# A masked attention stage: two items' banks become one, the spread logarithms get a third, and long helper instructions are cut in pieces

## The chip, the cores and the metric

The program runs on one core of a Trainium2 chip. The metric is the device time of one execution in microseconds. The kernel before has a median of 4720.53 us over 3 runs (4719.66 to 4724.81). The core has TensorE (PE, matrix products and transposes, which write only to the eight PSUM banks), VectorE (DVE), ScalarE (ACT), GpSimd (POOL) and SyncE, whose queue issues the transfers (SP). Each engine takes its own instructions strictly in order; they wait for one another by semaphores.

## The reference

A decoder of six blocks, each followed by a sum with its input and a layer norm, on x of 8 batches x 512 tokens x 256 features. The change touches the fourth block alone (`L1_attn`, stage 3 counting from 0):

```python
g = (x @ Wg.T + bg) ; v = (x @ Wv.T + bv)            # split in 16 heads of 16
dot = jnp.einsum('bhid,bhjd->bhij', g, g)
nrm = jnp.linalg.norm(g, axis=-1)
corr = dot / (nrm[..., :, None] * nrm[..., None, :] + 1e-08)
corr = corr * m                                       # m: j <= i and j >= i - 128
corr = (corr + 1.0) / 2.0
denom = jnp.mean(corr, axis=3) + 0.5
gene_fitness = 1.0 / (denom * jnp.sum(1.0 / denom, axis=2, keepdims=True))
attn = softmax(corr * gene_fitness[..., None] * m + (1.0 - m) * NEG)
out = (attn @ v) @ Wo.T + bo
```

## The kernel before

Stage 3 (`windowed_attention`) works through 8 batches. One batch is an iteration of 32 positions; a position s stands for a pair of heads p = s // 4 and a block of 128 query tokens qt = s % 4. The four engines walk the same 32 positions, each with its own lag, and iterations 1 to 6 are one hardware loop.

The division by the two norms is done through a tanh: each token's half logarithm is a bias on ScalarE, and the key tokens' half logarithms must be *spread* over all 128 partitions, one row per head. `log_norms` does that on TensorE: for each head a product of 128x128 with 128x512 into an own bank (`LB`, two banks, one for each head of the pair), both at the start of the pair's first position (L2163 in the profile). `tanh` on ScalarE reads them (L2342), GpSimd masks (L2565, L2569), VectorE multiplies with the dot products and sums (`corrs`, L2449), GpSimd masks again, ScalarE takes exponentials (L2355), TensorE turns them (`transposes`, L2186) into one bank (`TB`), ScalarE or VectorE copies that out (`copy_probsT`, L2300 and L2302), TensorE multiplies with the values (L2199).

The dot products (`dots`, L2171) go to two banks `S`, and those of position s wait until `corrs` of position s - 1 has read them. On TensorE a position is, in this order: `log_norms` (every fourth), the dot products of s - 1, the products with the values, the *items*, and the transposes of s - 11.

An item is a piece of other work that needs a bank for a moment, placed by the table `AT`: t0, t1 turn the next batch's tokens (L2207), g0, g1, v0, v1 project them (L2218), E0 to E3 turn the unit vectors (L2227), s0 to s7 sum over partitions (L2234), o0, o1 are the output projection (L2242). Items share the two banks `J` in turn: the product of an item waits (`wait_bank`) until the item *two* places before it has been read out. Who reads it out: ACT L2320 (t0), DVE L2410 (t1), DVE L2414 (g), ACT L2325 (v), ACT L2310 (E0, E2), DVE L2312 (E1, E3), DVE L2464 (s), DVE L2479 (o).

Beside these, once a batch: POOL squares g (L2560), DVE sums the squares over each head (L2419) and takes a floor (L2421), ACT takes logarithm and exponential (L2329, L2331), DVE makes inverse lengths and unit vectors (L2425 to L2439). POOL multiplies the result with the inverse sums (`normalise`, L2593, two of 128x512 at position 8 and two at 23, for the batch before) and adds the output bias to the residual (`pool_bias`, L183, 128x1024, at position 30). DVE finishes the layer norm (L2485, L2489, L215). The inverse sums travel through DRAM: SP L2093, L2095, DVE L2473, SP L2100, and eight transfers L2107.

## Time and profile before

| | value |
|---|---|
| median of 3 runs | 4720.53 us |
| the profiled execution | 4734.59 us, its span 4732.8 us |
| mean granted TensorE clock | 0.931 of full speed |
| stage 3 in the span | about 2520 to 3329 us |
| one loop iteration of stage 3 | 89.2 to 95.8 us |

The page of the profile gives shares over the whole program, of which this stage is a sixth; what matters is read inside it, from the timeline of one iteration. In timeline rows the first column is the start in us from the span's start, the second the time that the row's instructions cover, then engine, line, operation, what is written and read, the count, and in brackets how long the engine sat idle before and what ended it.

### The profile page before, as it was taken

To read this page: it belongs to the slowest core of one execution; us is meant where nothing else is said; L and a number is where in the kernel's file an instruction comes from. 1 tells how busy PE (TensorE), PEld (TensorE's weight loads), DVE (VectorE), ACT (ScalarE), POOL (GpSimd) and SP (SyncE) were. 2 spreads that over 40 slices of the span, in tenths; PEclk is the share of its full clock that TensorE was granted. 3 is DMA by queue.
4 is the path that set the end of the run, shared out by engine and by line. 5 is a ranking of instruction groups with operands and counts; after the bars stand their busy time and mean duration, and the time that the engine had idled before them with its cause. 6 is when DMAs were issued, how large, how long until landed. Compare 5 with 4: busy or idle time off the path is not lost. (4 is left out here: it accounts for less than half of the span.)

```text
span 4732.8 us, 72083 instructions
## 1 busy us (share of the span) xinstructions
PE 4142.7 (88%) x20364; PEld 2477.9 (52%) x20364; DVE 2388.6 (50%) x6374; ACT 1764.6 (37%) x4341; POOL 1207.4 (26%) x2195
## 2 busy tenths in 40 slices
PE   7888888888898896877877999997799999699998
PEld 4555554553444445666664555554333333477877
DVE  4444444554554555645543566564476664434333
ACT  4333334443443441111113666665255555211111
POOL 2222223332232232422323556554000000000000
PEclk9999999999999997888987899897699998899999
DMA  1000000001000000000001010001544341000000
GB/s 62 14 14 14 14 5 9 14 10 61 24 26 17 25 17 32 14 27 13 13 22 39 20 37 23 28 28 29 167 107 115 98 123 42 30 27 13 21 19 14
DMA packets 132763, 168.68 MB, mean 36 GB/s; under 512 B 20852, under 2 KB 95348, under 8 KB 131700
## 3 DMA queue, kind: packets, MB, share of 16 engines
q1 hardware_dynamic: 132600, 166.92, 12.0%
q8 instruction: 51, 0.84, 0.1%
q14 instruction: 112, 0.92, 0.1%
HBM read 114.91 MB, written 51.38 MB: 35 GB/s over the span
## 5 line engine op out<-in xcount | busy, mean ns | idle before, releaser
L344 POOL TENSOR_SCALAR arena<-arena 128x512 f32<-128x512 f32 (+3 forms) x800 | 467.2, 586 | 1318.9 <-DVE arena L456 1254.5
L435 ACT ACTIVATE arena<-bank,arena 128x512 f32<-128x512 f32 (+3 forms) x768 | 440.2, 579 | 284.7 <-DVE arena L452 280.9
L452 DVE TENSOR_REDUCE arena<-bank 128x1 f32<-128x512 f32 (+3 forms) x768 | 415.9, 547 | 227.6 <-PE bank L379 138.4
L388 PE MATMUL bank<-consts,arena 128*128 128x128 f32 x2304 | 390.0, 288 | 134.9 <-DVE arena L425 100.5
L1309 DVE TENSOR_REDUCE arena<-bank 128x1 f32<-128x512 f32 x512 | 339.9, 688 | 208.1 <-PE bank L1082 202.7
L227 POOL TENSOR_TENSOR small<-small,consts 128x4 f32<-128x4 f32 x48 | 48.8, 1017 | 1455.4 <-DVE small L207 1442.5
L388 PEld LDWEIGHTS bank<-consts,arena 128*128 128x128 f32 x2304 | 248.6, 142 | 304.9 <-POOL arena L344 165.1
L1236 ACT ACTIVATE arena<-bank 128x512 f32<-128x512 f32 x512 | 295.8, 597 | 288.8 <-PE bank L1093 274.8
L375 PE MATMUL bank<-arena 64*128 64x512 f32 (+3 forms) x1536 | 361.1, 537 | 9.5 <-ACT arena L435 7.6
L1498 PE MATMUL bank<-experts_parts 128*128 128x512 f32 x1440 | 354.0, 396 | 15.0 <-DVE experts_parts L1620 14.4
L156 ACT ACTIVATE arena<-bank 128x512 f32<-128x512 f32 (+1 forms) x152 | 90.8, 597 | 723.2 <-PE bank L126 318.1
L423 ACT ACTIVATE arena<-bank 128x512 f32<-128x512 f32 (+3 forms) x384 | 187.7, 489 | 342.0 <-PE bank L388 341.7
L1498 PEld LDWEIGHTS bank<-experts_parts 128*128 128x128 f32 x1440 | 273.3, 191 | 77.3 <-issue 14.5
L398 PE MATMUL bank<-arena 128*64 128x512 f32 (+3 forms) x1536 | 273.8, 499 | 15.2 <-DVE arena L425 13.5
L1732 PE MATMUL bank<-arena_parts 128*128 128x512 f32 x1152 | 279.3, 405 | 6.9 <-DVE weights_even L1884 6.9
L157 DVE TENSOR_SCALAR arena<-bank 128x512 f32<-128x512 f32 (+1 forms) x152 | 104.9, 690 | 353.3 <-PE bank L126 328.5
L194 DVE TENSOR_TENSOR hbuf<-bank,residual 128x256 f32<-128x256 f32 x128 | 54.4, 425 | 425.1 <-PE bank L176 425.1
L2342 ACT ACTIVATE arena<-bank,arena 128x256 f32<-128x256 f32 (+1 forms) x512 | 201.2, 453 | 162.8 <-PE bank L2163 162.8
L1093 PE MATMUL bank<-arena_parts 50*128 50x512 f32 x512 | 240.8, 499 | 22.6 <-ACT arena L1236 17.5
L1082 PE MATMUL bank<-arena_parts 48*128 48x512 f32 x512 | 246.0, 518 | 15.5 <-DMA arena_parts<-l1x_k_rows 12.3
L2449 DVE SCALAR_TENSOR_TENSOR weights_odd<-arena,bank 128x256 f32<-128x256 f32 (+1 forms) x512 | 177.7, 384 | 156.9 <-PE bank L2171 143.3
L1732 PEld LDWEIGHTS bank<-arena_parts 128*128 128x128 f32 x1152 | 225.4, 197 | 57.8 <-DVE weights_even L1884 10.1
(259 smaller groups left out, 7348.9 us busy)
## 6 DMA issues: line engine op xcount, KB each, us to landing
tokens_after<-result SPq DMA_DIRECT2D x40, 512.0 KB, 3.2
tokens<-tokens_after SPq DMA_DIRECT2D x40, 512.0 KB, 3.9
residual<-tokens_after SPq DMA_DIRECT2D x40, 512.0 KB, 3.9
l1x_q_rows<-arena_parts SPq DMA_DIRECT2D x24, 512.0 KB, 3.8
l1x_k_rows<-arena_parts SPq DMA_DIRECT2D x24, 512.0 KB, 3.8
arena_parts<-l1x_q_rows SPq DMA_DIRECT2D x64, 192.0 KB, 4.5
arena_parts<-l1x_k_rows SPq DMA_DIRECT2D x64, 192.0 KB, 5.0
arena<-l1a_inverse_rows SPq DMA_DIRECT2D x128, 64.0 KB, 2.0
```

Source lines behind the costliest of these rows:

```text
L344: nc.gpsimd.tensor_scalar(pr, pr, A.rinv[:, u:u + 1], 1.0, ALU.mult, ALU.mult).then_inc(A.probs_ready, 1)
L375: last = nc.tensor.matmul(S[:, 0:nk], A.query(pair, j, qt), A.keys(pair, j)[:, 0:nk], start=True, stop=not A.causal)
L388: last = nc.tensor.transpose(A.TB[u % 2][:, k * P:(k + 1) * P], A.probs[:, u % P_SLOTS, k * P:(k + 1) * P], A.ident)
L398: last = nc.tensor.matmul(A.Z[pair % 2][64 * j:64 * j + 64, c0:T], A.value(pair, j, k), A.probsT[:, pair % 2, j, k, c0:T], start=(k == 0), ...
L435: nc.scalar.activation(A.probs[:, u % P_SLOTS, 0:nk], A.S[u % PAIR_BANKS][:, 0:nk], ACT.Exp, bias=A.negmax[:, u:u + 1], accum_out=A.sums[: ...
L452: nc.vector.tensor_reduce(A.negmax[:, u:u + 1], A.S[u % PAIR_BANKS][:, 0:nk], AX, ALU.max, negate=True).then_inc(A.negmax_ready, 1)
L1082: nc.tensor.matmul(S[turn_of(UNITS * g + i)], q_stack[rows, tile, qt * P:(qt + 1) * P], k_stack[rows, tile, :], start=True, stop=True).the ...
L1093: nc.tensor.matmul(ST[n % 2], k_stack[rows, tile, k * P:(k + 1) * P], q_stack[rows, tile, :], start=True, stop=True).then_inc(stT_ready, 1)
L1236: nc.scalar.activation(probsT[:, turn_of(n // G), i % G, :], ST[n % 2], ACT.Exp, scale=d ** -0.5).then_inc(exp_done, 1)
L1309: nc.vector.tensor_reduce(negmax[g % 2][:, qt, column:column + 1], S[turn_of(n)], AX, ALU.max, negate=True).then_inc(max_done, 1)
L1498: last = nc.tensor.matmul(bank, wa, xa, start=(n == 0), stop=(n == len(parts) - 1))
L1732: last = nc.tensor.matmul(banks[m % RING][:], xa, wa, start=(n == 0), stop=(n == len(parts) - 1))
```

## The change

Four things, all in stage 3.

1. The spread logarithms get a third bank, taken from the items, and go round the three by heads. `log_norms` now makes one head: the odd head of a pair at the pair's first position, the even head of the *next* pair one position earlier, ahead of that position's transposes. `tanh` waits for each head by itself and signals each head.
2. The items have one bank. An item waits until the item just *before* it has been read out. The table `AT` is as it was.
3. Long instructions are cut: the squares (positions 5 and 7), the sums of squares (8 and 9), the unit vectors (12 and 13), `normalise` in eight pieces of 128x256 (positions 8, 9, 10, 12 and 21 to 24), the bias in four pieces of 128x256.
4. The bias moves from position 30 to 14, 16, 18 and 20 of the next iteration, and the second `invert` from 20 to 19.

```diff
--- before.py
+++ after.py
@@ windowed_attention: banks and the item list @@
-                S, LB, TB, Z, J = [banks[0][:], banks[1][:]], [banks[2][:], banks[3][:]], banks[4][:], banks[5][:], [banks[6][:], banks[7][:]]
+                S, LB, TB, Z, J = [banks[0][:], banks[1][:]], [banks[2][:], banks[3][:], banks[7][:]], banks[4][:], banks[5][:], banks[6][:]
...
+                def lb_bank(h):
+
+                    return 1 if h == 15 else h % 3
...
-                BEFORE = {key: order[n - 2] for n, key in enumerate(order) if n >= 2}
+                BEFORE = {key: order[n - 1] for n, key in enumerate(order) if n >= 1}
...
-                    return J[NUMBER[b if isinstance(b, int) else 1, name] % 2]
+                    return J
@@ TensorE @@
-                        def log_norms(b, p):
-
-                            if p % 2 == 0:
-                                e, n = (0, p // 4 + 1) if p // 2 % 2 == 0 else (1, p // 4 + 1)
-                                pe.wait_ge(eT_copied[e], b * 2 + n)
-                            wait_positive(pe, tanh_done, b * STEPS + QT * p)
-                            for j in range(2):
-                                nc.tensor.matmul(LB[j], w["l1a_pick"][:, 2 * (p % 2) + j, :], eT[:, p // 2, :], start=True, stop=True).then_inc(lb_ready, 1)
+                        def log_norms(b, h):
+
+                            gr = h // 4
+                            if h % 4 == 0:
+                                pe.wait_ge(eT_copied[gr % 2], b * 2 + gr // 2 + 1)
+                            user = {15: 13, 0: -4, 1: -1, 2: -2}.get(h, h - 3)
+                            wait_positive(pe, tanh_done, 2 * (b * STEPS + 4 * (user // 2) + QT) - 1 + user % 2)
+                            nc.tensor.matmul(LB[lb_bank(h)], w["l1a_pick"][:, h % 4, :], eT[:, gr, :], start=True, stop=True).then_inc(lb_ready, 1)
...
-                            pe.wait_ge(z_normed, b * G)
+                            pe.wait_ge(z_normed, b * 2 * G)
...
                         def iteration(b):
                             for s in range(STEPS):
                                 if s % QT == 0 and present(b, s):
-                                    log_norms(b, s // QT)
+                                    log_norms(b, s // QT * 2 + 1)
...
                                 for name in AT.get(s, []):
                                     if exists(b, name):
                                         item(b, name)
+                                if s % QT == QT - 1 and s < STEPS - 1 and present(b, s):
+                                    log_norms(b, s // QT * 2 + 2)
+                                if s == STEPS - 1 and exists(b, "t0"):
+                                    log_norms(b + 1, 0)
                                 if present(b, s - TURN_LAG):
                                     transposes(b, s - TURN_LAG)
@@ ScalarE, tanh @@
-                            act.wait_ge(lb_ready, b * 16 + 2 * p + 2)
...
                             for j in range(2):
                                 h = 2 * p + j
-                                last = nc.scalar.activation(tanhs[:, (2 * s + j) % TANHS, c0:2 * P], LB[j][:, (qt - 1) * P + c0:(qt + 1) * P], ACT.Tanh,
-                                                            bias=half_ln[:, qt, h:h + 1])
-                            last.then_inc(tanh_done, 1)
+                                act.wait_ge(lb_ready, b * 16 + 2 * p + j + 1)
+                                nc.scalar.activation(tanhs[:, (2 * s + j) % TANHS, c0:2 * P], LB[lb_bank(h)][:, (qt - 1) * P + c0:(qt + 1) * P], ACT.Tanh,
+                                                     bias=half_ln[:, qt, h:h + 1]).then_inc(tanh_done, 1)
@@ VectorE @@
-                        def lengths(b):
-                            dve.wait_ge(squared, b + 1)
-                            nc.vector.tensor_reduce(norm2, square.rearrange("p t (h c) -> p (t h) c", c=d), AX, ALU.add).then_inc(norm2_ready, 1)
-                            dve.wait_ge(norm2_ready, b + 1)
+                        def lengths(b, c):
+                            dve.wait_ge(squared, b * 2 + c + 1)
+                            nc.vector.tensor_reduce(norm2[:, 2 * c * H:2 * (c + 1) * H], square[:, 2 * c:2 * c + 2, :].rearrange("p t (h c) -> p (t h) c", c=d),
+                                                    AX, ALU.add).then_inc(norm2_ready, 1)
+                            if c == 0:
+                                return
+                            dve.wait_ge(norm2_ready, b * 2 + 2)
                             nc.vector.tensor_scalar(norm2, norm2, 1e-36, None, ALU.max).then_inc(floor_ready, 1)
...
-                                    if s == 9:
-                                        lengths(b + 1)
+                                    if s in (8, 9):
+                                        lengths(b + 1, s - 8)
                                     if s == 12:
-                                        units(b + 1)
+                                        inverse_lengths(b + 1)
+                                    if s in (12, 13):
+                                        units(b + 1, s - 12)
...
-                                    if s == 20:
+                                    if s == 19:
                                         invert(b - 1, 1)
@@ GpSimd @@
-                        def normalise(b, c):
-                            pool.wait_ge(inverse_loaded[c], b * 128 + 128)
-                            for gr in (2 * c, 2 * c + 1):
-                                apart(pool, L.passed["pool"])
-                                nc.gpsimd.tensor_tensor(inverse[:, gr, :], z_raw[:, gr, :], inverse[:, gr, :], ALU.mult).then_inc(z_normed, 1)
+                        def normalise(b, n):
+
+                            gr, cols = n // 2, slice(n % 2 * 2 * P, n % 2 * 2 * P + 2 * P)
+                            pool.wait_ge(inverse_loaded[gr // 2], b * 128 + 128)
+                            apart(pool, L.passed["pool"])
+                            nc.gpsimd.tensor_tensor(inverse[:, gr, cols], z_raw[:, gr, cols], inverse[:, gr, cols], ALU.mult).then_inc(z_normed, 1)
+
+                        def bias_residual(b, t):
+                            pool.wait_ge(L.residual_loaded, b * 16 + 16)
...
+                            nc.gpsimd.tensor_tensor(L.residual[:, t, :], L.residual[:, t, :], w["l1a_bo"], ALU.add).then_inc(L.residual_biased, 1)
...
-                                    if s == 7:
-                                        squares(b + 1)
+                                    if s in (5, 7):
+                                        squares(b + 1, (s - 5) // 2)
...
-                                    if s == 8:
-                                        normalise(b - 1, 0)
-                                    if s == 23:
-                                        normalise(b - 1, 1)
+                                    if s in (8, 9, 10, 12):
+                                        normalise(b - 1, (8, 9, 10, 12).index(s))
+                                    if s in (21, 22, 23, 24):
+                                        normalise(b - 1, s - 17)
...
-                                if present(b, 0) and s == 30:
-                                    if isinstance(b, int) and b == 0:
-                                        pool.wait_ge(bias_made, 1)
-                                    pool_bias(nc, pool, L, b)
-
-                        squares(0)
+                                if present(b, -1) and s in (14, 16, 18, 20):
+                                    bias_residual(b - 1, (s - 14) // 2)
```

TensorE around the start of a pair of heads, positions 7 and 8 of the loop, before (L2171 dot products, L2186 transposes, L2163 the spread logarithms, L2199 values):

```order
L2171 MATMUL bank<-arena 128x256 x2
L2175 REGISTER_ALU
L50 REGISTER_ALU
L2186 MATMUL bank<-consts,arena 128x128 x2
L50 REGISTER_ALU
L2163 MATMUL bank<-arena,weights_odd 128x512 x2
L50 REGISTER_ALU
L2171 MATMUL bank<-arena 128x256 x2
L2199 MATMUL bank<-arena 32x128 x4
```

The same place after (the lines are L2175, L2190, L2167 and L2203 now):

```order
L2175 MATMUL bank<-arena 128x256 x2
L2164 REGISTER_ALU
L2167 MATMUL bank<-arena,weights_odd 128x512
L2179 REGISTER_ALU
L50 REGISTER_ALU
L2190 MATMUL bank<-consts,arena 128x128 x2
L50 ISA
L2167 MATMUL bank<-arena,weights_odd 128x512
L50 REGISTER_ALU
L2175 MATMUL bank<-arena 128x256 x2
L2203 MATMUL bank<-arena 32x128 x4
```

One of the two products has moved across the transposes; their number is the same.

VectorE at positions 9 and 10 before (L2302 copy out of the transposes' bank, L2457 and L2459 denominators, L2419 and L2421 the lengths, L2449 `corrs`):

```order
L2302 COPY arena<-bank 128x2x256
L2457 TENSOR_SCALAR arena<-arena 128x8
L2458 REGISTER_ALU
L2459 RECIPROCAL arena<-arena 128x8
L2418 REGISTER_ALU
L2419 TENSOR_REDUCE arena<-arena 128x64
L2421 TENSOR_SCALAR arena<-arena 128x64
L2444 REGISTER_ALU
L50 REGISTER_ALU
L2448 REGISTER_ALU
L2449 SCALAR_TENSOR_TENSOR weights_odd,arena<-arena,bank 128x128
```

After, from the end of position 8 on (L2311, L2472, L2427, L2464 in the roles of L2302, L2457, L2419, L2449):

```order
L2311 COPY arena<-bank 128x2x128
L2426 ISA
L2427 TENSOR_REDUCE arena<-arena 128x32
L2459 REGISTER_ALU
L2463 REGISTER_ALU
L2464 SCALAR_TENSOR_TENSOR weights_odd,arena<-arena,bank 128x256
L2463 REGISTER_ALU
L2464 SCALAR_TENSOR_TENSOR weights_odd,arena<-arena,bank 128x256
L2303 REGISTER_ALU
L2311 COPY arena<-bank 128x2x256
L2472 TENSOR_SCALAR arena<-arena 128x8
L2473 REGISTER_ALU
```

Half of the sum of squares now stands one position earlier, ahead of position 9's `corrs`; the other half and the floor stay where the whole was.

## Rows read from the trace of the kernel before

**Rows 1.** Windows of loop iterations; after the busy times: clock, DMA share, GB/s.
```profile
2637.20:2727.10 89.90, 81.84 (x510) 47.17 (x504) 55.76 (x220) 59.80 (x154) 55.07 (x130) 0.94 0.10 30
...
2821.80:2911.30 89.50, 83.26 (x508) 47.65 (x504) 55.71 (x220) 58.94 (x152) 53.15 (x125) 0.92 0.10 30
...
3000.50:3096.30 95.80, 88.53 (x508) 50.27 (x504) 55.85 (x220) 59.23 (x152) 54.47 (x129) 0.88 0.09 28
```
**Rows 2.** What PE waited for in 2637 to 3096 us: total, times, longest.
```profile
PE bank L2171 <- DVE weights_odd L2449: 24.3, 24, 2.5
PE bank L2186 <- DVE arena L2302: 8.0, 25, 0.5
PE bank L2163 <- ACT arena L2342: 1.5, 5, 0.3
```
**Rows 3.** Timeline, PE: item t1, position 1.
```profile
2823.25 0.65 PE L2207 MATMUL bank<-consts,tokens 128*128 128x128 f32 x4
```
**Rows 4.** Timeline, ACT: position 1, its copy and the reading out of t0.
```profile
2822.93 0.60 ACT L2300 ACTIVATE arena<-bank 128x512 f32<-128x512 f32 x1 [2.47 <-PE bank L2186]
...
2824.62 0.62 ACT L2320 ACTIVATE xT<-bank 128x512 f32<-128x512 f32 x1
```
**Rows 5.** Timeline, PE then DVE: item g1 and the reading out of E3.
```profile
2833.53 1.99 PE L2218 MATMUL bank<-weights_odd,xT 128*128 128x256 f32 x8
...
2834.38 0.69 DVE L2312 COPY arena<-bank 128x512 f32<-128x512 f32 x1
```
**Rows 6.** Timeline, PE then DVE: item s4 and the reading out of E1.
```profile
2880.56 0.39 PE L2234 MATMUL bank<-arena 128*128 128x8 f32 x2
...
2880.08 0.68 DVE L2312 COPY arena<-bank 128x512 f32<-128x512 f32 x1
```
**Rows 7.** Timeline, POOL positions 21 to 24, then PE's o0.
```profile
2879.61 0.41 POOL L2565 TENSOR_SCALAR_AFFINE_SELECT arena<-arena 128x256 f32<-128x256 f32 x1 [1.18 <-ACT arena L2342]
...
2883.89 2.50 POOL L2593 TENSOR_TENSOR arena<-arena 128x512 f32<-128x512 f32 x2
...
2886.45 3.72 PE L2242 MATMUL bank<-weights_odd,arena 128*128 128x256 f32 x16
```
**Rows 8.** Timeline around position 9: DVE, POOL, then PE.
```profile
2844.11 1.20 DVE L2419 TENSOR_REDUCE arena<-arena 128x64 f32<-128x1024 f32 x1
2845.34 1.10 DVE L2421 TENSOR_SCALAR arena<-arena 128x64 f32<-128x64 f32 x1
...
2843.90 2.49 POOL L2593 TENSOR_TENSOR arena<-arena 128x512 f32<-128x512 f32 x2
...
2846.91 1.22 PE L2171 MATMUL bank<-arena 16*128 16x256 f32 x4 [2.52 <-DVE weights_odd L2449]
```
**Rows 9.** Lines L2421 and L2468: shortest, median, longest ns.
```profile
L2421 DVE TENSOR_SCALAR arena<-arena x8: 195/1101/1105, 2536.5 to 3124.4; 128x64 f32<-128x64 f32 x8
L2468 DVE SCALAR_TENSOR_TENSOR arena<-arena x64: 166/168/1703, 2565.3 to 3279.9; 128x8 f32<-128x8 f32 x64
```
**Rows 10.** Timeline around position 31: POOL, DVE, PE.
```profile
2815.65 2.35 POOL L183 TENSOR_TENSOR residual<-residual,weights_odd 128x1024 f32<-128x1024 f32 x1
2816.54 1.48 DVE L2468 SCALAR_TENSOR_TENSOR arena<-arena 128x8 f32<-128x8 f32 x1
2817.95 1.79 DVE L215 TENSOR_SCALAR result<-hbuf,small 128x256 f32<-128x256 f32 x4
...
2820.81 0.70 PE L2171 MATMUL bank<-arena 16*128 16x256 f32 x4 [1.98 <-DVE weights_odd L2449]
```
**Rows 11.** Windows of three short stretches: columns as in rows 1.
```profile
2847.00:2854.00 7.00, 7.00 (x27) 3.52 (x28) 3.91 (x17) 4.79 (x11) 3.78 (x11) 0.50 0.00 0
2729.00:2738.00 9.00, 9.00 (x37) 5.69 (x36) 4.02 (x16) 5.19 (x14) 4.11 (x11) 0.50 0.20 62
2818.00:2821.00 3.00, 1.02 (x4) 0.19 (x5) 2.75 (x10) 1.42 (x4) 2.08 (x6) 1.00 0.03 9
```
**Rows 12.** Timeline, DVE: the reading out of the last o0.
```profile
3316.49 0.69 DVE L2479 TENSOR_TENSOR hbuf<-bank,residual 128x512 f32<-128x512 f32 x1 [16.20 <-PE bank L2242]
```

44 lines of the change are left out of this document (28 added, 16 removed).

## The prediction

> **What bounds the kernel now.** I read the windows of the loop iterations first, since the page averages over six stages. An iteration takes 89 to 96 us, PE is busy in 82 to 89 of them, DVE in 56, ACT in 59, POOL in 55 [rows 1]. So PE, which works in order, sets the pace, and the other three have a third of the time free. The list of what PE waited for comes next: over five iterations 24.3 us for `corrs` (L2449), 8.0 us for the copies out of the transposes' bank (L2302) and 1.5 us for ScalarE at the spread logarithms [rows 2]. That is 33.8 / 5 = 6.8 us of an iteration, all that earlier logarithms, more banks or shorter helper instructions can give back directly. The third reading is the granted clock: three iterations show 0.94, 0.92 and 0.88 [rows 1], so 5.4, 7.2 and 11.5 us of them (time times one minus clock), 8.0 on average, went to stretches at 1.2 instead of 2.4 GHz. Last comes the timeline of one iteration, for each place that the change touches.
>
> What follows from a PE that hardly waits: a bank for the items taken away is paid by PE at once, while a third bank for the logarithms helps only where PE waits for them, which is 1.5 us in five iterations.
>
> **The item bank, a cost.** Each item now waits for the reading out of the one before. For each I compare, in the timeline before, when the item starts and when its forerunner has been read out; both move together, since the reading out hangs on transposes or products that PE issued just before.
> - t1 starts at 2823.25 [rows 3]. t0 is read out by ACT at position 1, behind a copy, a pair of tanh and a copy of z: 2824.62 + 0.62 = 2825.24 [rows 4]. PE would stand 2.0 us. Behind the waiting t1 stand the transposes of that position, and behind them DVE's and ACT's copies.
> - g1 starts at 2833.53, E3 is read out by DVE until 2834.38 + 0.69 = 2835.07: 1.55 us [rows 5].
> - s4 starts at 2880.56, E1 is read out until 2880.76: 0.2 us [rows 6]. Of this size, 0.15 to 0.3 us, are seven places in all (s7, g0, s0, v0, v1, s4, s5); the other items find the bank free. 7 x 0.2 = 1.4 us.
> - o0 waits for all pieces of `normalise`. The 12 masks of positions 21 to 23 take 2879.61 to 2883.89, 0.36 us each, and two products of 128x512 take 2.50 until 2886.39, right ahead of o0 at 2886.45 [rows 7]. After, three masks of position 24 (1.1 us) stand ahead of the last piece: o0 is 1.0 us late, less some 0.1 because PE itself comes later. 0.9 us.
>
> Sum per iteration 2.0 + 1.55 + 1.4 + 0.9 = 5.85 us, seven times (t, g, v in batches 0 to 6, s7 and o in 1 to 7): 41 us. Before the loop five items in a row each wait for a reading out of 0.69 [rows 12], 3.5 us, of which the halved squares give back about 1.5: +2. After it o1 waits for the reading out of o0: +0.7. Cost 44 us. Bounds: if the waits fall into others that are there anyway, 20 us; if each also delays the next helper, 55.
>
> **The pieces, a gain.** At position 9 DVE does the sum of squares (1.20) and the floor (1.10) ahead of `corrs`, and PE stands 2.52 us [rows 8]. The floor takes 0.195 at its shortest, 1.10 in the median [rows 9]; it ends with POOL's pair of 2.49. After, half of the sum stands where DVE waits for the logarithms' products anyway, and POOL does one piece there: 2.3 - (0.6 + 0.2) = 1.5 us less, six times: 9 us. At position 31 L2468 takes 1.48 instead of 0.17 beside POOL's bias of 2.35, ahead of 1.79 for the layer norm, and PE stands 1.98 us [rows 9, 10]. With the bias gone from there the gap loses 1.3 us; the timeline shows four such gaps in the loop, two smaller and one after it: 8 us. The unit vectors in halves and the bias's new places lie beside ScalarE's and PE's work, where POOL has 35 us free in an iteration: nothing, and at most 3 us either way if they stretch a DVE instruction as at position 31. The earlier second `invert` moves the inverse sums ahead of position 21 by about as much as `normalise` moves: nothing.
>
> The page "GPSIMD Engine Reference", section "1. Specifications", of the Trainium skill says that GpSimd shares its SBUF interfaces with VectorE and contends with some of its instructions. By that rule the stretched floor comes from POOL's pair beside it, and this trace agrees (1.10 against 0.195 us).
>
> **The logarithms, a small gain.** The products are as many and as long as before. ACT waits for them, but DVE does not wait for ACT's tanh in the loop, so their earlier half shortens nothing but PE's own waits: 0.3 us an iteration for ACT, and some 0.1 at the pair of transposes behind them. 7 x 0.4 = 3 us. The split leaves the same work between two dot products, so the other waits of L2186 and L2171 stay. Bounds 0 and 7 x 1.9 = 13 (all waits of the first and second kind other than the two long gaps).
>
> **Sum.** 44 - 9 - 8 - 3 = +24 us on the profiled execution's 4734.6 us. That one lies 14 us above the median, so the change is added to the median: 4720.5 + 24 = 4744.5.
>
> **The clock, both ways.** In each loop iteration there is a stretch at half clock from the gap of position 9 on (2847 to 2854 at 0.50), and one iteration has one from t1's place on (2729 to 2738 at 0.50); yet a gap of 1.98 behind a logarithm product went by at 1.00 [rows 11]. Ten us at half clock cost 5. If the shorter gap ends the stretch at position 9, 7 x 5 = 35 us come back. If the new stand of 2.0 us at t1, among short products, brings one to the five iterations that now have none there, 5 x 5 = 25 us are lost. I put the two against each other and take 0: the gap of 9 only shrinks to 1.0, and t1's is new.
>
> The page "TensorE: Matmul & The Clock Gate" of the Trainium skill, section "A second HAM failure mode: psum-queue depth-cycling", tells of a kernel whose TensorE idles briefly between groups of products as it goes round its banks, and whose clock swings between its two levels for it. By that rule the item bank's waits cost clock too, which is the second rival below; no row of before has those waits.
>
> **Rivals.**
> 1. Faster. PE's long gap of position 9 is what drops the clock, and without it the stretch stays at 2.4 GHz. For it: the stretch is there in every loop iteration, and so is the gap. Against it: the timeline shows half clock in the last positions of two iterations behind gaps below 0.5 us only, and the bank costs more than both gaps together. Time: 4744.5 - 35 = 4710, lower still where the waits at the bank are covered (4690). It decides if more than about four of the seven stretches go.
> 2. Slower by more. Waits of 2.0 us at t1 and 1.55 at g1 bring stretches at half clock: 4744.5 + 25 = 4770. For it: rows 11, second row. Against it: rows 11, third row.
> 3. No difference. The added waits and the freed ones come out even, because t1 and g1 stand for less than I read, the readers having caught up: 20 - 20, 4720 to 4729. Against it: both readings out are held by transposes that PE issues itself.
> 4. The change does less than it says: the third bank goes unused because ACT is too late for the odd head. Then the 3 us are missing: 4747, inside the forecast.
>
> **How the numbers follow.** Forecast (with 4) 0.42, its own range 4730 to 4760; rival 2 0.16; rival 3 0.16; rival 1 0.26. The measurement tells from no change what is over 0.2%, 9.4 us. Slower 0.57 (4730 and above), same 0.17 (4711 to 4730), faster 0.26. Range 4697 to 4774: it takes in most of rivals 1 and 2 and leaves out some 0.2.
>
> **What would show it.** In the profile after, PE waits at L2211 (t1) for ACT's reading out for about 2 us and at the projection (g1) for DVE for 1.5 in each iteration; o0 waits for the last piece of `normalise`; the floor takes 0.2 and its gap falls from 2.5 to about 1; the gaps of position 31 fall below 1. The list of PE's waits grows from 6.8 to about 10 us an iteration. I am wrong if the waits at t1 and g1 are under 0.5 us, if the granted clock in the loop moves by more than 0.03, or if PE's waits for `corrs` fall to near nothing.

## The result, and the profile after

The changed kernel takes 4820.67 us (median of 4 runs, 4820.22 to 4822.63) against 4722.67 us for the kernel before, run beside it. The ratio is 1.0196, with a 95% interval of 1.0171 to 1.0221: 98 us slower in the medians, where 24 were forecast, and above the forecast's upper end of 4774. The profiled execution after has a time of 4820.77 us, a span of 4818.9 us and a mean clock of 0.918; before it was 4734.59, 4732.8 and 0.931. I account for the difference of the two spans, 86.1 us.

I cut both traces at the first transpose of the tokens (t0) of each iteration, and at the first product of the next stage, and compare the stretches.

| stretch | before, us | after, us | difference |
|---|---|---|---|
| up to the first t0 (code that the change leaves alone) | 2524.1 | 2534.5 | +10.4 |
| before the loop: items of batch 0 | 25.8 | 37.9 | +12.2 |
| iteration 0 | 87.4 | 79.4 | -8.0 |
| iterations 1 to 5 | 459.1 | 516.3 | +57.2 |
| iterations 6 and 7 and the drain | 238.5 | 264.2 | +25.6 |
| after the stage, to the end | 1398.0 | 1386.7 | -11.3 |

The first and the last row are code that the change leaves alone, and scatter: the sixteen kernels below have the same code up to the first t0 and reach it between 2520 and 2536 us, and the last stretch takes 1387 to 1404 us in them. The stage itself, the four rows between them, is 87.0 us longer, and the fourth row is most of it. The windows of iterations 1 to 5 of the kernel after, with the columns of [rows 1]:

```profile
2651.80:2752.01 100.21, 87.22 (x508) 50.66 (x504) 53.85 (x222) 60.32 (x153) 56.70 (x138) 0.90 0.10 29
2752.01:2853.78 101.77, 89.46 (x509) 52.25 (x505) 56.82 (x222) 60.05 (x152) 55.88 (x135) 0.87 0.09 27
2853.78:2966.19 112.41, 103.24 (x508) 58.07 (x505) 56.45 (x222) 60.28 (x152) 55.59 (x135) 0.74 0.08 25
...
sum 516.27, PE 459.10 PEld 264.62 DVE 280.74 ACT 300.72 POOL 279.66; mean PE 91.82 PEld 52.92 DVE 56.15 ACT 60.14 POOL 55.93
```

And the sum of the same five iterations of the kernel before:

```profile
sum 459.08, PE 423.33 PEld 242.85 DVE 278.79 ACT 296.68 POOL 270.92; mean PE 84.67 PEld 48.57 DVE 55.76 ACT 59.34 POOL 54.18
```

TensorE runs the same 508 matrix instructions an iteration in both, but is busy for 91.8 us instead of 84.7: 35.8 us more in five iterations, which is the clock alone. Its idle time is total minus busy, 57.2 against 35.7 us: 21.4 us more. 35.8 + 21.4 = 57.2. So in these iterations the mechanism of the sum (waits) is two fifths of the loss, and the clock, which the sum priced at nothing, is three fifths. Over the whole stage busy time grows by 57.5 us and idle time by 29.5. The sign does not hold everywhere: iteration 0 is 8.0 us shorter, with 10.2 us less of busy time and a granted clock of 0.87 instead of 0.77.

What TensorE waited for in the kernel after, 2652 to 3168 us (total, times, longest; compare [rows 2]):

```profile
PE bank L2175 <- DVE weights_odd L2464: 24.2, 29, 2.6
PE bank L2211 <- ACT xT L2329: 9.4, 5, 2.0
PE bank L2222 <- DVE arena L2321: 7.7, 5, 1.5
PE bank L2190 <- DVE arena L2311: 5.7, 15, 0.5
PE bank L2246 <- POOL arena L2615: 5.2, 5, 1.3
PE bank L2238 <- DVE arena L2321: 1.4, 5, 0.3
PE bank L2222 <- DVE arena L2479: 1.0, 3, 0.3
PE bank L2238 <- DVE hbuf L2494: 0.9, 5, 0.2
PE bank L2238 <- DVE arena L2422: 0.7, 4, 0.2
```

The second, third and fifth rows are the stands at t1, g1 and o0, each once in an iteration: 1.9, 1.5 and 1.0 us. The first row did not shrink, though it lost its longest entry of position 9. The timeline of the kernel after shows why: first position 9 of an iteration (the answer to [rows 8]), then the turn of the loop (the answer to [rows 10]).

```profile
2683.55 0.70 PE L2175 MATMUL bank<-arena 16*128 16x256 f32 x4 [1.05 <-DVE weights_odd L2464]
...
2848.56 0.17 DVE L2483 SCALAR_TENSOR_TENSOR arena<-arena 128x8 f32<-128x8 f32 x1
2848.65 1.69 DVE L215 TENSOR_SCALAR result<-hbuf,small 128x256 f32<-128x256 f32 x4
2851.97 0.42 DVE L2464 SCALAR_TENSOR_TENSOR weights_odd<-arena,bank 128x256 f32<-128x256 f32 x1 [1.63 <-ACT arena L2363]
...
2852.79 0.70 PE L2175 MATMUL bank<-arena 16*128 16x256 f32 x4 [2.50 <-DVE weights_odd L2464]
```

Position 9 went from 2.52 to 1.05 us as forecast. At the turn the stretched instruction is back at 0.17 us, and yet TensorE waits 2.50 us there: VectorE now stands idle for 1.63 us ahead of `corrs`. The row names ScalarE's exponentials (L2363), but the last of them ended at 2851.49, half a microsecond before `corrs` began, and the exponentials that this `corrs` waits for in the code are older ones; at two of the five turns (1.92 and 1.73 us) the row names no releaser. In the kernel before that idleness was 0.25 us (timeline, VectorE at the turn):

```profile
2819.99 0.42 DVE L2449 SCALAR_TENSOR_TENSOR weights_odd<-arena,bank 128x256 f32<-128x256 f32 x1 [0.25 <-issue]
```

Last, the clock from t0 on, in a window of the kernel after that holds the stand at t1, and then in windows of the kernel before at the start of two iterations:

```profile
2753.00:2766.00 13.00, 11.34 (x45) 7.32 (x44) 4.33 (x18) 5.92 (x15) 4.13 (x11) 0.50 0.15 43
```
```profile
2821.80:2836.00 14.20, 14.15 (x98) 9.43 (x94) 9.08 (x38) 10.56 (x28) 7.98 (x22) 1.00 0.29 89
2911.30:2925.00 13.70, 13.65 (x94) 9.08 (x90) 9.15 (x38) 10.85 (x29) 8.28 (x24) 1.00 0.28 89
```

In 13 us, 1.7 of them the stand, TensorE gets through 45 matrix instructions at 1.2 GHz, where it did 98 and 94 in 14 us at 2.4 GHz. The stand at t1 isn't always what the half clock begins with. Three more windows of the kernel after: ahead of t1's stand in this same iteration, then ahead of it and behind it in the fourth.

```profile
2752.50:2754.00 1.50, 1.50 (x10) 1.04 (x8) 0.40 (x4) 0.53 (x2) 0.00 (x0) 0.55 0.00 0
2966.19:2970.00 3.81, 1.84 (x19) 1.49 (x16) 1.40 (x10) 2.68 (x7) 1.52 (x5) 1.00 0.00 0
2971.50:2976.50 5.00, 5.00 (x23) 3.02 (x22) 3.13 (x13) 1.74 (x5) 2.19 (x6) 0.50 0.37 108
```

In the first of the two iterations the clock was already down before the stand began at 2754.2, behind the gap of 2.53 us at the turn of the loop; in the other it fell behind the stand. So it is in three of the five iterations (the first, fourth and fifth) that the clock falls behind t1's stand, and in two that it is down before it.

### The profile page after: what moved, and what is told of

Its sections match the earlier page's. It is cut to its first block and busy times, and to the rows that moved or that the text cites. A ratio compares the mean times of both kernels' runs of the same rounds, so it can differ in the third digit from the quotient of the medians.

```text
span 4818.9 us, 72505 instructions
## 1 busy us (share of the span) xinstructions
PE 4200.3 (87%) x20364; PEld 2510.9 (52%) x20364; DVE 2387.6 (50%) x6390; ACT 1770.3 (37%) x4341; POOL 1217.7 (25%) x2259
## 5 line engine op out<-in xcount | busy, mean ns | idle before, releaser
L2464 DVE SCALAR_TENSOR_TENSOR weights_odd<-arena,bank 128x256 f32<-128x256 f32 (+1 forms) x512 | 177.3, 383 | 143.1 <-PE bank L2175 113.2
```

## The experiments

Each kernel is given with its edit, what was expected, and what was measured. The ratio is to the kernel before, run on the same chip beside it; its median was 4719.0, 4738.2, 4731.9, 4728.3 and 4727.5 us in the five groups of runs, so the ratios are to be compared, not the times. The first two rows are the runs of the result. The columns on the loop come from one profiled execution each (that of the kernel before lies 14 us above its first median): the mean of iterations 1 to 5, and TensorE's busy and idle time in it.

| kernel | median | ratio, 95% interval | iteration | busy | idle |
|---|---|---|---|---|---|
| before | 4722.7 | 1 | 91.8 | 84.7 | 7.2 |
| after | 4820.7 | 1.0196, 1.0171 to 1.0221 | 103.3 | 91.8 | 11.4 |
| one_item_bank | 4817.2 | 1.0197, 1.0170 to 1.0224 | 106.5 | 94.2 | 12.3 |
| t1_waits | 4799.7 | 1.0168, 1.0137 to 1.0198 | 101.1 | 92.1 | 9.1 |
| banks_alone | 4813.7 | 1.0203, 1.0175 to 1.0232 | 102.7 | 91.3 | 11.4 |
| pieces_alone | 4751.9 | 1.0070, 1.0053 to 1.0087 | 96.7 | 89.0 | 7.7 |
| t1_filled | 4750.1 | 1.0051, 1.0023 to 1.0079 | 94.1 | 86.7 | 7.4 |
| after_early | 4801.1 | 1.0156, 1.0124 to 1.0187 | 99.2 | 89.9 | 9.3 |
| bias_moved | 4740.6 | 1.0004, 0.9985 to 1.0023 | 91.8 | 84.7 | 7.1 |
| front_pieces | 4711.4 | 0.9964, 0.9930 to 0.9999 | 88.9 | 81.5 | 7.5 |
| after_filled | 4794.1 | 1.0141, 1.0096 to 1.0185 | 103.0 | 94.8 | 8.2 |
| front_filled | 4774.2 | 1.0080, 1.0051 to 1.0110 | 96.7 | 91.1 | 5.5 |
| back_pieces | 4761.4 | 1.0057, 1.0033 to 1.0082 | 98.0 | 90.1 | 7.9 |
| after_prologue | 4798.4 | 1.0137, 1.0108 to 1.0166 | 101.8 | 91.5 | 10.3 |
| after_filled_half | 4785.9 | 1.0107, 1.0071 to 1.0143 | 100.5 | 92.9 | 7.6 |
| front_filled_half | 4723.0 | 0.9990, 0.9969 to 1.0012 | 91.5 | 86.2 | 5.3 |
| lengths_halved | 4715.1 | 0.9961, 0.9940 to 0.9981 | 88.9 | 81.5 | 7.4 |
| after_mended | 4778.4 | 1.0093, 1.0057 to 1.0129 | 101.0 | 92.3 | 8.7 |

### Which part: the bank, the logarithms or the pieces

**one_item_bank**: the kernel before with the items in one bank, the other bank unused.

```diff
-                BEFORE = {key: order[n - 2] for n, key in enumerate(order) if n >= 2}
+                BEFORE = {key: order[n - 1] for n, key in enumerate(order) if n >= 1}
...
-                    return J[NUMBER[b if isinstance(b, int) else 1, name] % 2]
+                    return J[0]
```

> The kernel before with one item bank in place of two, nothing else (one bank lies idle). Theory A (the item bank is the loss, and most of it is clock): the waits at t1, g1 and the small ones appear as in the changed kernel, about 5 us an iteration, half-clock time grows by 5 us or more of lost time an iteration, and with 10 us before the loop the time is 4780 to 4815. Theory B (the losses come from the split logarithms and the pieces): the bank costs its waits alone, 41 + 3 us at most, 4750 to 4768, with a granted clock in the loop within 0.02 of before. Theory C (unchanged stages and code placement): under 4740.

**t1_waits**: the kernel before with all its banks; only t1 waits for t0 to be read out.

```diff
                             pe.wait_ge(L.tokens_loaded, b * 16 + 32)
+                            if k == 1:
+                                pe.wait_ge(xT_copied[0], b + 2)
```

> The kernel before, two item banks, with one wait more: t1 waits until t0 has been read out. It prices one stand of 2.0 us in each iteration by itself. If a stand costs only its own length: 7 x 2.0 = 14 us, 4730 to 4738. If it also brings a stretch at half clock behind it: 30 to 50 us, 4750 to 4770, and the granted clock of the loop falls by 0.03 or more.

**banks_alone**: parts 1 and 2 of the change without 3 and 4. **pieces_alone**: parts 3 and 4 without 1 and 2.

> The changed kernel without the pieces and moves: one item bank, three banks for the logarithms by heads. Against one_item_bank it gives what the third bank and the split logarithms are worth by themselves: by my working 3 us faster than that one, 0 to 13. Theory A: 4775 to 4815. If splitting the logarithms costs clock (dense work spread thinner), it is slower than one_item_bank by 10 us or more.

> The changed kernel with its banks and logarithms as before: only the pieces, the moved bias and the earlier invert. Theory A: they help or are neutral, 4695 to 4722, the gap of position 9 falls from 2.5 to about 1 us. The gap at the loop's turn tells two causes apart: if VectorE's turn of the loop costs it 1.6 to 1.9 us that the bias beside it used to hide, the gap stays at 2.0 to 2.5 us here too and VectorE shows idle time ahead of its first instruction of the new turn; if that idle time came with the banks, it is below 0.5 us. Theory B: slower than before by 10 us or more.

The one bank alone gives the whole loss (1.0197 against 1.0196). The third bank for the logarithms adds nothing to it that these intervals tell from zero. The pieces are no gain of 17 us, as the sum had them, but a loss of 0.5 to 0.9%. And a single stand of 2 us at t1, which is 13 us for seven batches by its length, costs 1.4 to 2.0%, some 80 us: more than either case of its expectation. Its list of waits and its sum of five iterations:

```profile
PE bank L2209 <- ACT xT L2322: 9.3, 5, 2.0
```
```profile
sum 505.58, PE 460.24 PEld 263.11 DVE 279.10 ACT 296.24 POOL 270.04; mean PE 92.05 PEld 52.62 DVE 55.82 ACT 59.25 POOL 54.01
```

Idle time rose by 1.9 us an iteration, as the stand is long; busy time by 7.4.

### Is it the idle engine that costs the clock

**t1_filled**: as t1_waits, but TensorE computes through the stand.

```diff
                             wait_bank(pe, b, f"t{k}")
+                            if k == 1:
+                                for _ in range(4):
+                                    nc.tensor.matmul(bank_of(b, "t1"), w["l1a_pick"][:, 0, :], w["l1a_pick"].rearrange("p a b -> p (a b)"), start=True, stop=True)
+                                pe.wait_ge(xT_copied[0], b + 2)
```

> The kernel before, in which t1 waits for the reading out of t0 as in t1_waits (4799.7 us there), but PE does four useless products of 128x128 by 128x512 (about 0.47 us each, 1.9 us) in t1's own bank ahead of that wait, so that it computes through the stand. If it is PE's idleness in the stand that brings the half clock: the iterations keep the 1.9 us (7 x 1.9 = +13 us) and the clock loss goes back from 16 to about 8 us an iteration, 4730 to 4740 in all. If the price comes from the length alone (work behind it late, helpers out of step), the time stays at 4790 to 4810 with the clock loss at 16 us an iteration.

The expectation had one size wrong: a product of 512 columns is two passes of 0.47 us, so four take 3.70 us. Timelines of TensorE at t1, first of t1_waits, then of t1_filled, and the latter's sum:

```profile
2737.63 0.49 PE L2171 MATMUL bank<-arena 16*128 16x128 f32 x4
2740.17 0.65 PE L2209 MATMUL bank<-consts,tokens 128*128 128x128 f32 x4 [2.05 <-ACT xT L2322]
2740.66 0.60 PE L2186 MATMUL bank<-consts,arena 128*128 128x128 f32 x4
2741.19 1.20 PE L2171 MATMUL bank<-arena 16*128 16x256 f32 x4
```
```profile
2729.28 0.49 PE L2171 MATMUL bank<-arena 16*128 16x128 f32 x4
2729.70 3.70 PE L2208 MATMUL bank<-weights_odd 128*128 128x512 f32 x8
2733.24 0.60 PE L2211 MATMUL bank<-consts,tokens 128*128 128x128 f32 x4
```
```profile
sum 470.26, PE 433.35 PEld 246.61 DVE 279.05 ACT 296.19 POOL 270.01; mean PE 86.67 PEld 49.32 DVE 55.81 ACT 59.24 POOL 54.00
```

The dot products behind the stand take 1.20 us instead of 0.70 in t1_waits: the clock has halved. In t1_filled t1 starts 4.98 us behind t0 (2728.26), 1.4 us later than in t1_waits (2740.17 - 2736.61 = 3.56), and the kernel is still 1.2% faster than t1_waits: busy time without the useless products is 86.7 - 3.7 = 83.0 us, that is, all of the loss of clock is back. The time of 4750.1 us lies above the 4730 to 4740 expected; the products, twice as long as meant, are 7 x 3.7 = 26 us by themselves, and the ratio of 1.0051 is 24. Nothing else differs between the two kernels. This shows for t1 that the price in clock is for TensorE standing idle and not for the lateness of the work behind it. One thing it leaves open: in t1_waits the clock falls during or behind t1's stand in two of the five iterations, and in the other three it is at half already before the stand, behind a gap of 1.9 or 2.0 us at the turn; t1_filled has gaps as long at the turn, and each of its five iterations starts at full clock. How a stand at t1 acts on the gap ahead of it the traces don't say.

The section "A second HAM failure mode: psum-queue depth-cycling" of the page "TensorE: Matmul & The Clock Gate" in the Trainium skill tells of a kernel in which short idling between groups of products, as banks are gone round, makes the clock swing. t1_waits against t1_filled agrees: 7.4 us of clock an iteration for 1.9 us of idleness.

### The other stands

**after_early**: ScalarE reads t0 out at position 0. **back_pieces**: the kernel before with only the second half of `normalise` in pieces, and the second `invert` at 19.

```diff
# after_early, against after
-                                    if s == 1:
+                                    if s == 0:
                                         copy_xT(b)
# back_pieces, against before
-                                    if s == 23:
-                                        normalise(b - 1, 1)
+                                    if s in (21, 22, 23, 24):
+                                        normalise_piece(b - 1, s - 17)
```

> The changed kernel with ScalarE's reading out of t0 one position earlier (position 0 instead of 1). PE's waits at t1 fall from 2.0 to under 0.5 us (five iterations: 9.4 to under 2.5). If the stand at t1 carries most of the loss: 4750 to 4775, clock loss in the loop 15.5 to about 10 us an iteration. If the stands at g1 (1.55) and o0 (1.0) bring half clock by themselves once t1's is gone: 4795 to 4815, only the 1.7 us per iteration are saved.

> The kernel before with only the second half of normalise in four pieces at positions 21 to 24 (and the second invert one position earlier). o0 waits 1.2 us for the last piece. Theory: this stand is what pieces_alone lost its time to, though its other cuts gain: iterations 4 to 8 us longer than before, clock loss 8 to 12 us an iteration, 4745 to 4775. Rival: the stand costs its own length, 7 x 1.2 = 8 us, 4728 to 4745.

In after_early the wait at t1 is gone from the list and idle time falls by 2.1 us an iteration, and it came out by its second case (4795 to 4815): 1.0156 is hardly below the 1.0196 of after, so what is left keeps the clock down. back_pieces adds only the stand at o0 to TensorE's list, 5.7 us in five iterations, and takes 5.4 us more of busy time an iteration. Its windows; o0's stand is 1.1 us and the gap of position 9 is 2.5 us in all five iterations. Below them one of the stands at o0, and a window around it:

```profile
2642.00:2732.71 90.71, 81.79 (x509) 47.17 (x505) 58.43 (x220) 59.76 (x154) 55.18 (x132) 0.94 0.10 29
2732.71:2839.93 107.22, 100.89 (x509) 57.23 (x505) 55.51 (x220) 58.81 (x152) 53.20 (x127) 0.76 0.09 28
2839.93:2930.68 90.75, 81.83 (x509) 47.17 (x505) 58.55 (x220) 59.52 (x153) 54.94 (x132) 0.94 0.09 28
2930.68:3037.86 107.18, 100.91 (x508) 57.25 (x504) 58.34 (x220) 58.77 (x152) 53.22 (x127) 0.76 0.09 28
...
2707.78 3.72 PE L2242 MATMUL bank<-weights_odd,arena 128*128 128x256 f32 x16 [1.14 <-POOL arena L2599]
...
2676.00:2730.00 54.00, 50.07 (x320) 29.38 (x316) 34.41 (x130) 34.76 (x93) 33.19 (x81) 1.00 0.07 22
```

The same code with the same stand takes 90.7 or 107.2 us. In four of the five iterations, both of 90.7 us among them, o0's stand went by at full clock; both of 107.2 us are at half clock from near their start, behind a gap of 2.0 us at the turn of the loop and long before their o0. So a stand doesn't have a fixed price in clock. That the edit costs 0.3 to 0.8% is measured; that it does so through the stand at o0 is not shown, since most of the half clock comes elsewhere in the iteration. Such a difference between iterations would also explain why the runs of one kernel can lie up to 70 us apart (front_pieces; the kernel before, up to 49), and it forbids reading one profiled execution to 1 us.

**after_filled** and **after_filled_half**: the changed kernel with useless products at t1, g1 and o0, in the first of 8.5 us an iteration, in the second of 4.2, the stands' own length. **after_mended**: t0 read out at position 0, the second half of `normalise` whole, and the order before the loop as in after_prologue.

```diff
# after_filled_half, against after
+                        def filler(b, h, widths):
...
+                            for cols in widths:
+                                nc.tensor.matmul(LB[lb_bank(h)][:, 0:cols], w["l1a_pick"][:, 0, :], w["l1a_pick"].rearrange("p a b -> p (a b)")[:, 0:cols], start=True, stop=True)
...
+                            if k == 1:
+                                filler(b, 2, (512, 512))
...
+                            if name == "g1":
+                                filler(b, 4, (512, 256))
...
+                            if name == "o0":
+                                filler(b, 14, (512,))
```

> The changed kernel with useless products of 128x128 by 128x512 ahead of its three longest stands: four at t1, three at g1, two at o0, written to the bank of spread logarithms that comes next; all waits stay. Theory (idle stands drop the clock, and that is most of the loss): clock loss in the loop falls from 15.5 to 4 to 7 us an iteration, the iterations from 103 to 93 to 96 us, 4750 to 4765 in all. Rival (the loss comes from the stands' length and the order of the helpers): no change, 4810 to 4825.

> after_filled with products sized to the stands by what they measured (0.94 us for one of 512 columns, two passes of 0.47): 1.9 us at t1, 1.4 at g1, 0.9 at o0, together 4.2 us where after_filled had 8.5. Theory (idle stands drop the clock): iterations 93 to 97 us (the stands' own length stays, 5 us over the 91.8 of before), 4745 to 4775 in all. Rival (length and order of the helpers): 4800 to 4825 as the changed kernel.

> The changed kernel with ScalarE's reading out of t0 at position 0, the second half of normalise and the second invert as before the change, and ScalarE's logarithm of batch 0 ahead of its readings out of the values. Waits at t1 and o0 go (14.6 us in five iterations), g1's 1.5 us stays, the stretch before iteration 0 falls from 37.9 to 31 us. If the half clock came with the stands at t1 and o0: iterations 91 to 95 us, 4735 to 4765. If one stand of 1.5 us at g1 is enough to keep it: iterations 97 to 101 us, 4770 to 4800.

after_filled was too long by the error of size above, missed its 4750 to 4765 and says little. after_filled_half brings the ratio from 1.0196 to 1.0107 without taking any wait away, some 42 us, but misses its 4775: busy time without the useless products is 92.9 - 4.2 = 88.7 us, 4.0 above the kernel before. after_mended came out by its second reading: with t1's and o0's stands gone, 7.6 us an iteration of busy time above the kernel before are still there. Its list still has the 1.5 us at g1 and the short ones, and also gaps of 2.5 us at three of the five turns; no run has g1's stand alone, so that this stand keeps the clock down is not shown. Both say the same: no single stand carries the loss, and taking away t1's and o0's doesn't end it. What the 4.0 us left in after_filled_half hang on I did not separate; the gaps of `corrs` (24.5 us in five iterations, longest 2.7) and the short waits at the bank are still in it.

### The gaps that the pieces were to close

**bias_moved**: the kernel before with only part 4's bias, in pieces at positions 14 to 20.

```diff
-                                if present(b, 0) and s == 30:
...
-                                    pool_bias(nc, pool, L, b)
+                                if present(b, -1) and s in (14, 16, 18, 20):
+                                    bias_residual(b - 1, (s - 14) // 2)
```

> The kernel before with the residual's bias alone in pieces at positions 14, 16, 18, 20 of the next iteration. Theory: VectorE needs 1.6 to 1.9 us at the turn of its loop anyway, which the stretched L2468 and the layer norm beside POOL's bias only hid; PE's gap there stays at 2.0 to 2.5 us, L2468 takes 0.17, VectorE shows an idle 1.6 us at the turn, time within 10 us of before. Rival (the prediction's step): the gap falls to 0.6 us, 5 to 10 us faster.

Timeline of bias_moved at the turn of the loop, VectorE and then TensorE (compare [rows 10]):

```profile
2819.71 0.32 DVE L2468 SCALAR_TENSOR_TENSOR arena<-arena 128x8 f32<-128x8 f32 x1
2819.95 1.62 DVE L215 TENSOR_SCALAR result<-hbuf,small 128x256 f32<-128x256 f32 x4
2823.18 0.42 DVE L2449 SCALAR_TENSOR_TENSOR weights_odd<-arena,bank 128x256 f32<-128x256 f32 x1 [1.61 <-issue]
...
2824.01 0.70 PE L2171 MATMUL bank<-arena 16*128 16x256 f32 x4 [2.01 <-DVE weights_odd L2449]
```

In the kernel before, L2468 begins at 2816.54 and the next `corrs` at 2819.99, 3.45 us later; here it is 2823.18 - 2819.71 = 3.47 us. L2468 and L215 shrink by 1.16 and 0.17 us, and the idleness behind L215 grows by 1.36 us, from 0.25 to 1.61; it waits for nothing that the profile shows, and so it does at all five turns (1.53 to 1.78 us). VectorE needs these 3.5 us at the turn of its loop with POOL's bias beside it or without; taking the stretch away gains nothing.

**lengths_halved**: the kernel before with only the squares and their sums in halves. **front_pieces**: with the first half of `normalise` in four pieces as well.

```diff
-                                    if s == 9:
-                                        lengths(b + 1)
+                                    if s in (8, 9):
+                                        lengths(b + 1, s - 8)
...
-                                    if s == 7:
-                                        squares(b + 1)
+                                    if s in (5, 7):
+                                        squares(b + 1, (s - 5) // 2)
```

> The kernel before with only the cuts around position 9: squares and sums of squares in halves, the first half of normalise in four pieces; the second half, the bias, the unit vectors and all banks as before. PE's gap at position 9 falls from 2.5 to about 1.0 us, o0 waits for nothing. If the cut is good by itself: 9 us less, up to 35 more if the half clock behind that gap goes too, 4685 to 4712. If a shorter gap gives only its own length and the clock falls elsewhere: within 10 us of before.

> The kernel before with only the squares and their sums in halves; POOL's pair of normalise at position 8 stays whole. If half of the sum out of the gap is what helps: gap of position 9 from 2.5 to 1.9 us, 4705 to 4725. If the stretched floor beside POOL's pair (1.10 us) counts as much: 4715 to 4735, no gain that can be told.

Both are faster than the kernel before, lengths_halved by 0.2 to 0.6%, front_pieces by 0.0 to 0.7%. The second iteration of the loop in lengths_halved, the sum of the five, and TensorE at position 9 with a window behind it:

```profile
2735.35:2824.17 88.82, 81.29 (x508) 46.84 (x505) 56.14 (x221) 59.12 (x152) 53.94 (x128) 0.96 0.10 32
...
sum 444.42, PE 407.31 PEld 234.57 DVE 280.63 ACT 296.00 POOL 270.46; mean PE 81.46 PEld 46.91 DVE 56.13 ACT 59.20 POOL 54.09
```
```profile
2848.83 0.70 PE L2171 MATMUL bank<-arena 16*128 16x256 f32 x4 [2.07 <-DVE weights_odd L2452]
...
2850.17:2856.17 6.00, 6.00 (x16) 2.88 (x16) 4.50 (x16) 3.90 (x9) 2.52 (x7) 0.50 0.00 0
```

TensorE's idle time is 7.4 us an iteration against 7.2 before, so nothing of the gain is idleness saved; busy time falls by 3.2 us. The gap of position 9 only shrank from 2.52 to 2.07 us, and the granted clock of the iterations, 0.88 to 0.94 before, is 0.94 to 0.96. Its sign is rival 1's, but the stretch at half clock behind position 9 is still there (last row above), 6.8 us long in four iterations and 10 in the first; in the kernel before it is about 10 us long in three, 6.8 in one and 24 in the fifth. The stretches that the kernel before has at the start or the end of three iterations are missing too; why, no run separates.

**front_filled** and **front_filled_half**: front_pieces with useless products in the gaps at the turn and at position 9 (6.6 and 3.3 us an iteration).

> The kernel front_pieces (4711 us) with useless products of the same size in the two long gaps that it keeps: four at the turn of the loop (gap 1.96 us), three at position 9 (gap 1.51 us), in the bank of the next item. If these gaps still bring half clock: the loss of 3.5 to 5.4 us an iteration falls to 1 to 2, 4690 to 4705. If not: 4705 to 4720, since the products only fill gaps.

> front_pieces with 1.9 us of useless products in the gap of 1.96 us at the turn and 1.4 in that of 1.51 at position 9. If half clock follows these gaps: the stretch of 6.8 us at half clock in each iteration goes, 4690 to 4705. Rival: PE arrives at the spread logarithms before ScalarE is through its two table loads (1.28 us each), waits there over 1 us, and the half clock comes behind that wait instead: 4705 to 4730.

The first are too long again: 1.0080, where a gain was expected. The second came out by its rival's time: one iteration runs at a clock of 1.00 in 87.29 us, two at 0.88 in 96. Windows of front_filled_half, and its timeline at position 12, ScalarE and TensorE:

```profile
2639.12:2735.47 96.35, 91.23 (x517) 51.52 (x513) 55.48 (x221) 59.27 (x153) 54.79 (x130) 0.88 0.10 30
2735.47:2822.76 87.29, 81.21 (x516) 47.08 (x512) 55.37 (x221) 59.54 (x154) 55.12 (x131) 1.00 0.09 29
```
```profile
2663.94 1.28 ACT L2338 ACT_TABLE_LOAD   x1
2665.51 1.28 ACT L2340 ACT_TABLE_LOAD   x1
2668.63 3.78 PE L2163 MATMUL bank<-arena,weights_odd 128*128 128x512 f32 x4 [2.06 <-ACT arena L2351]
```

With the gap of position 9 filled, TensorE comes earlier to the spread logarithms of position 12 and waits for ScalarE, which loads its table twice around the logarithm. The four passes behind that wait take 3.78 us instead of 1.9. A part of the idle time was moved: 10.1 us of waiting for ScalarE at the logarithms in five iterations, against 4.4 in front_pieces, while TensorE's idle time as a whole fell from 7.5 to 5.3 us an iteration. That the half clock comes with this wait is not shown: the iteration of 87.29 us has the same wait of 2.06 us and went through it at full clock.

### Before the loop

**after_prologue**: the changed kernel with ScalarE's logarithm of batch 0 ahead of its readings out of the values.

```diff
+                        log_lengths(0)
                         for c in range(2):
                             value(-1, c)
-                        log_lengths(0)
```

> The changed kernel with ScalarE's logarithm and guess (log_lengths) of batch 0 ahead of its two readings out of the values, before the loop. If the logarithm was held up by these readings out: the stretch before the first t0 of iteration 0 falls from 37.9 to 28 to 33 us and the time by 4 to 10 us. If it is TensorE's half clock (0.60 there) that makes the stretch long, it falls by under 2 us.

The stretch fell from 37.9 to 31.0 us. Timeline of the kernel after, VectorE's floor, ScalarE's readings out of v0 and v1, and its logarithm:

```profile
2549.48 0.20 DVE L2432 TENSOR_SCALAR arena<-arena 128x64 f32<-128x64 f32 x1
...
2551.43 0.60 ACT L2334 ACTIVATE weights_odd<-bank 128x512 f32<-128x512 f32 x1 [15.14 <-PE bank L2222]
2554.17 0.60 ACT L2334 ACTIVATE weights_odd<-bank 128x512 f32<-128x512 f32 x1 [2.15 <-PE bank L2222]
2554.78 1.28 ACT L2338 ACT_TABLE_LOAD   x1
```

The floor is there at 2549.7, and the logarithm waits behind v1 until 2554.8. With one bank v1 can only be computed once v0 is read out, so ScalarE's two readings out come late and hold up the chain on which the unit vectors hang.

## Why the prediction was wrong

- **The item bank's waits: the long ones right.** t1 1.9 (2.0 forecast), g1 1.5 (1.55), o0 1.0 (0.9) us an iteration; the short ones sum to about 0.8, not 1.4. TensorE's idle time rose to 11.4 us an iteration, where about 10 were forecast. Two gains that the forecast set against these waits did not come, at the turn and at the logarithms (below).
- **The clock "both ways", taken at 0: the step that failed.** The prediction saw that a stand of 2.0 us at t1 could bring half clock and priced it at 25 us at most, against 35 that might come back. Measured by itself (t1_waits) such a stand brings 7.4 us of slower work an iteration, 37 us in five; the kernel with o0's stand alone has 5.4 (back_pieces), the changed kernel without t1's and o0's 7.6 (after_mended). They don't add up: all together bring 7.1 in the changed kernel, 35.8 us in iterations 1 to 5. The prediction's own sign for this came true: the granted clock of these iterations moved by more than 0.03, from 0.91 to 0.85. Setting the two signs off against each other was where it went wrong: the gap of 1.98 us that went by at full clock was one sample of something that varies from one iteration to the next (in the kernel before itself, the iteration behind the turn's gap of 2.15 us starts at half clock), and the 35 us that were to come back stood on a gap that was only shortened. It is rival 2 in its sign and mechanism, but its 25 us were too few and its chance of 0.16 too low.
- **Position 9: right in size.** The gap fell to 1.05 us. By itself the halved sum also gives clock back (lengths_halved, 3.2 us an iteration), which has the sign of rival 1, though the stretch behind position 9 only gets shorter; under the bank's stands that gain can't be seen.
- **The turn of the loop, 8 us gained: wrong.** The gap is 2.50 us. A stretched instruction was read as the cause of a gap, though the work behind it could not have begun sooner: bias_moved has the same 3.5 us there.
- **o0 as a cost of the bank: wrongly placed.** back_pieces and pieces_alone show that the stand comes from cutting the second half of `normalise`, with the old banks too. That cut costs 0.3 to 0.8% (back_pieces), bias_moved costs nothing and front_pieces gains, so of the parts run alone only this one loses (the unit vectors in halves were not run alone), and it goes far to explain what turned the pieces from a forecast gain of 17 us into a loss of 0.7%.
- **Before the loop, +2: wrong.** +12.2 us. Five readings out were priced by their own 0.69 us each; what was missed is that ScalarE's logarithm stands behind two of them on a queue that works in order. Putting it first gave 6.9 us back; the rest of that stretch, at a clock of 0.68 in after_prologue, was not taken apart. Here too a part is clock: of the 12.2 us, 6.3 are more busy time for the same products, at a clock of 0.60 instead of 0.74.
- **The logarithms, 3 us: not told apart from nothing.** The waits of L2186's kind fell from 8.0 to 5.7 us and ScalarE's 1.5 us went; the runs with and without the third bank have the same ratio.

## What to carry to other kernels

In this kernel, where TensorE sets the pace and is nearly always busy, a new stand of 2 us cost about six times its length, and one extra wait put into the kernel before measured it. A list of waits alone, before and after, would have shown a third of the loss. When an engine is late behind a stretched instruction, ask when the work behind it could have begun without the stretch. The smallest edit is as good as any here: halving the sum of squares alone runs at 0.9961 of the kernel before, and front_pieces, at 0.9964, can't be told from it.

## What the runs showed of the hardware that I had not expected

- The clock follows idleness in a way that the iteration's own code doesn't fix: 90.7 and 107.2 us by turns for the same instructions and the same stand at o0 (back_pieces).
- VectorE stands idle for 1.5 to 1.8 us at the turn of the hardware loop without any wait that the profile shows (bias_moved, all five turns). What it does there the profile doesn't say.
- ScalarE's table load takes 1.28 us, and in front_filled_half only 0.29 us lie between the end of the first load (2665.22) and the second (2665.51), with the logarithm in them. The page "ScalarE: Activation LUTs" of the Trainium skill, section "What ACT_TABLE_LOAD costs", gives 1283 ns for the load and about 1380 ns of draining for each switch; the first figure agrees, the second doesn't show in this trace, where the load begins as the instruction before it ends (2554.77 and 2554.78 in the rows before the loop).
